# A convolution and quantization stage whose left tap moves to ScalarE and GpSimd, with three output banks and the int16 cast on GpSimd

## The chip, the cores and the metric

The kernel runs as one program on 8 cores of one Trainium2 chip. The time is the device time of the slowest core, in microseconds. Engines: PE is TensorE (PEld its weight loads), DVE VectorE, ACT ScalarE, POOL GpSimd, SP the queue that issues most DMAs. Lines such as L1107 are lines of the kernel before.

## The reference, cut to what matters

The whole is a gated state-space layer with a residual and a layer norm, then a feed-forward layer with quantized activations and ternary weights, again with a residual and a layer norm. The change lies in the second:

```python
def act_quant(x):
    scale = 127.0 / jnp.clip(jnp.max(jnp.abs(x), axis=-1, keepdims=True), 1e-05)
    return jnp.clip(jnp.round(x * scale), -128, 127) / scale

h = bit_linear(x, w1)                                 # 1024 -> 4096
h = depthwise_conv1d(h.transpose(0, 2, 1), conv_w, conv_b)   # 3 taps along the tokens
h = h.transpose(0, 2, 1)
h = jax.nn.silu(h)
return bit_linear(h, w2)                              # 4096 -> 1024
```

`bit_linear` quantizes its input per token and its weights to -1, 0, 1. After it the kernel computes `_layernorm(x + ffn)`. Each core holds 2048 tokens of one sequence.

## The kernel before

The program has two stages. In the first (to about 663 us) the core does the attention-like layer, makes the weights ternary, and normalizes and quantizes the residual row tile by row tile (the "ladder"; functions `*_tile`). The second (`*_stage_c`) is the feed-forward layer, and only it is changed.

Stage c works on NG = 8 groups of 256 tokens. A group has NP = 16 steps, and each step makes two of the 32 blocks of 128 hidden channels. Every engine runs a hand-written loop over the same step number i (L = i // 16 is the group, p = i % 16 the step in it); semaphores join them. In a step:

- `pe_m1` (L788): 16 matmuls, two blocks of 128 channels x 258 tokens, into one of two PSUM buffers ps_m1.
- `dve_evict` (L1126): VectorE scales the 516 columns out of PSUM into hpre. It waits for the taps of two steps back, since hpre is double.
- `act_tap` (L1440): ScalarE makes the middle tap with its bias, two activations of 256, into sc_a.
- `dve_conv` (L1107, L1115): VectorE adds the left tap to both halves, then the right tap to both. It does so for the step before (i - 1).
- `act_silu` (L1451, L1455): ScalarE takes SiLU into the ring hact and the absolute value into habs.
- `dve_max` (L1170): VectorE keeps the running maximum over channels, for step i - 2.

When a group's channels are done, its maxima are known: TensorE transposes them (L843) in step MXP = 4 of the next group, VectorE makes the scale columns acol (`dve_mx`, L1136 to L1142), TensorE broadcasts them along a row into the PSUM bank ps_s (L821, step MXP + 1), and in the eight steps of QUANT_AT VectorE multiplies 1024 columns of hact by that row into int16 (`dve_quant`, L1153), reading ps_s, and ScalarE casts them to bf16 into hq_b (`act_cast`, L1462). `pe_m2` (L769) multiplies them with w2, from step M2P = 10 of the next group on: eight matmuls of 512 columns a step, four for each half of 512 outputs. Eight steps give one tile of 128 tokens. The halves lie in the two banks of ps_o; VectorE adds the residual (`dve_o_half`, L1187), ScalarE squares and normalizes (L1469, L1474), and GpSimd makes the small columns between (`pool_stage_c`, a loop over the 16 tiles, L1597 to L1612). GpSimd does nothing else in steady groups. In the first 33 steps (LADDER_STEPS) the ladder's last tiles run beside the loop; GpSimd's share of it (`pool_tile`, with one addition of 128x1024, L1527) ran in its own loop ahead of `pool_stage_c`.

The order of VectorE's calls in a step, which fixes what stands behind a waiting instruction, is this:

```python
            if p == MXP + 1 and 0 <= q < NG:
                dve_mx(v, q)
            if p in QUANT_AT and 0 <= q < NG:
                dve_quant(v, q, QUANT_AT[p])
            if i < NP * NG:
                dve_evict(v, L, p)
            if 1 <= i <= NP * NG:
                dve_conv(v, i - 1)
            if 2 <= i <= NP * NG + 1:
                dve_max(v, *divmod(i - 2, NP))
```

TensorE's order in a step: broadcast (in step 5), first matmuls, second matmuls (the other half of the unit before, then this unit's first half), and, in single steps, the transposes of the maxima and the dequantization rows (L801).

Of the kernel before, what the change touches and what calls it, by code (L numbers as in the profile page):

```python
# [151 lines left out]
def build_nc():  # L152
    nc = bass.Bass("TRN2", target_bir_lowering=False)
# [150 lines left out]
    ps_s = psum(st_c, "ps_s", [128, 512])  # L304
# [501 lines left out]
    def pe_stage_c(pe):  # L806
# [6 lines left out]
        for i in range(M2_STEP + NP * NG + 1):  # L813
            L, p = divmod(i, NP)
            q, u = L - 1, i - M2_STEP
            if p == MXP + 1 and 0 <= q < NG:
                pe.wait_ge(mx_v, 3 * q + 2)
                if q >= 1:
                    pe.wait_ge(q_v, 8 * q)
                for si in range(2):  # L820
                    mm = pe.matmul(ps_s[:, si * 128:(si + 1) * 128],  # L821
# [277 lines left out]
    def dve_conv(v, n):  # L1099
        p = n % NP  # L1100
        for i in range(2):
            m = 2 * p + i
# [3 lines left out]
            v.wait_ge(conv_a, k + 1)
            v.scalar_tensor_tensor(sa, h[:, 0:GW], s_cw[:, m:m + 1], sa, OP.mult, OP.add  # L1107
                                   ).then_inc(conv_c, 1)
        for i in range(2):
            m = 2 * p + i  # L1110
            k = 2 * n + i
            h = hpre[n % 2][:, i * HW:(i + 1) * HW]
            sa = sc_a[n % 2][:, i * GW:(i + 1) * GW]
            v.wait_ge(conv_c, k + 1)
# [30 lines left out]
    def dve_quant(v, q, j):  # L1145
        J = 8 * q + j
        c0 = (J % 12) * 1024
        if j == 0:
            v.wait_ge(s2_bc, q + 1)
        if J >= 2:  # L1150
# [40 lines left out]
    def dve_stage_c(v):  # L1191
# [557 lines left out]
```

## Time and profile before

| | us |
|---|---|
| median of the runs shown (1220.28 to 1221.67) | 1220.97 |
| the profiled execution's own time | 1223.04 |
| its span on the slowest core, core 0 | 1221.4 |
| spans of the eight cores | 1210.3 to 1221.4 |
| busy of that span: PE / DVE / ACT / POOL | 1100.1 / 814.6 / 792.9 / 230.5 |

A busy time is the time in which at least one instruction of the engine is on record; a matmul's record is longer than its share of the pipeline. Idle time of an engine costs only where another waits for it. In the lists of instructions, the mean is that of one record; consecutive records of VectorE and ScalarE overlap a little, so the distance of two starts, not the record, is what an instruction costs in a row.

### The profile page before, as it was taken

What the parts mean: (1) busy time and instruction counts of PE and PEld (TensorE: products, weight loads), DVE (VectorE), ACT (ScalarE), POOL (GpSimd) and SP (SyncE); (2) the same over time, 40 slices, a digit from 0 to 9 for tenths busy, and PEclk for the clock granted to TensorE, in tenths of its full rate; (3) what the DMA queues carried; (4) which work ended last, traced back from release to release, by engine and by line L of the source; (5) the groups of instructions that cost most, each with busy time, mean ns of one, the idle gap of its engine ahead of it and who ended that gap; (6) DMA issues with size and microseconds to landing.
All of it is one profiled execution on the core that took longest, in us unless ns stands there. A gap on an engine that the chain in (4) does not pass through costs nothing.

```text
span 1221.4 us, 26328 instructions; the slowest of 8 cores (1210.3 to 1221.4 us)
## 1 busy us (share of the span) xinstructions
PE 1100.1 (90%) x8620; PEld 844.3 (69%) x8622; DVE 814.6 (67%) x1502; ACT 792.9 (65%) x1248; POOL 230.5 (19%) x375
## 2 busy tenths in 40 slices
PE   5978999999999899899999664889999999999986
PEld 4457888988888788788888443556565656565633
DVE  4237554342526547376663998989898989898950
ACT  4147548586754747548373886978787878787842
POOL 0024012011212535245351110100000000000011
PEclk9899999999999999899999997999999999999999
DMA  8568757677653856676559210112020211201001
GB/s 254 178 218 264 236 191 249 205 238 245 208 181 102 231 179 209 228 209 237 176 171 281 99 41 30 54 44 61 36 61 36 61 36 42 55 30 42 35 35 69
DMA packets 85302, 169.74 MB, mean 139 GB/s; under 512 B 31796, under 2 KB 48855, under 8 KB 85168
## 3 DMA queue, kind: packets, MB, share of 16 engines
q1 hardware_dynamic: 77520, 146.60, 38.3%
q10 hardware_dynamic: 7648, 21.47, 4.9%
q8 instruction: 70, 1.15, 0.4%
q14 instruction: 64, 0.52, 0.1%
HBM read 138.41 MB, written 29.64 MB: 138 GB/s over the span
## 4 chain that ended last, share of the span: by engine, by line
PE 59%; DVE 15%; issue 13%; ACT 8%; DMA 2%; SPq 1%; DVEq 1%; POOL 1%; ACTq 1%; POOLq 0%
PE ps_a L714 11%; PE ps_a L716 11%; PE ps_a L715 11%; PE ps_o L769 8%; PE ps_m L788 7%; DVE sc_a L1107 3%; DVE hpre L1126 3%; DVE rmax L1170 2%; DVE sc_a L1115 2%; ACT sc_a L1440 2%; PE ps_a L684 2%; PE ps_a L685 2%; PE ps_a L686 2%; PE ps_tr L591 1%; DMA stream<-w1t_f 1%
## 5 line engine op out<-in xcount | busy, mean ns | idle before, releaser
L788 PE MATMUL ps_m<-r1qg,w1q 128*128 128x258 bf16 x2048 | 251.8, 277 | 28.4 <-DVE hpre L1126 28.4
L788 PEld LDWEIGHTS ps_m<-r1qg,w1q 128*128 128x128 fp8e4 x2048 | 200.7, 99 | 80.8 <-issue 34.6
L769 PE MATMUL ps_o<-w2q,hq_b 128*128 128x512 fp8e4 x1024 | 241.4, 380 | 13.7 <-DVE o_t L1187 10.6
L769 PEld LDWEIGHTS ps_o<-w2q,hq_b 128*128 128x128 bf16 x1024 | 98.1, 98 | 120.6 <-issue 26.6
L1440 ACT ACTIVATE sc_a<-hpre,s_convb,s_cw 128x256 f32<-128x256 f32 x256 | 139.0, 590 | 56.7 <-DVE hpre L1126 53.6
L714 PE MATMUL ps_a<-X_hi,Wout_hi 128*128 128x256 bf16 (+1 forms) x448 | 124.7, 278 | 13.9 <-DVE X_lo L1081 13.9
L715 PE MATMUL ps_a<-X_lo,Wout_hi 128*128 128x256 bf16 (+1 forms) x448 | 124.5, 278 | 0.0
L716 PE MATMUL ps_a<-X_hi,Wout_lo 128*128 128x256 bf16 (+1 forms) x448 | 124.3, 277 | 0.0
L715 PE MATMUL ps_a<-X_lo,Win_hi 128*128 128x256 bf16 (+1 forms) x448 | 122.1, 272 | 0.0
L714 PE MATMUL ps_a<-pB_h,WD_hi 128*128 128x256 bf16 (+1 forms) x448 | 122.0, 272 | 0.0
L715 PE MATMUL ps_a<-pB_l,WD_hi 128*128 128x256 bf16 (+1 forms) x448 | 122.0, 272 | 0.0
L714 PE MATMUL ps_a<-X_hi,Win_hi 128*128 128x256 bf16 (+1 forms) x448 | 121.9, 272 | 0.0
L716 PE MATMUL ps_a<-X_hi,Win_lo 128*128 128x256 bf16 (+1 forms) x448 | 121.7, 272 | 0.0
L716 PE MATMUL ps_a<-pB_h,WD_lo 128*128 128x256 bf16 (+1 forms) x448 | 121.6, 271 | 0.0
L1107 DVE SCALAR_TENSOR_TENSOR sc_a<-hpre,s_cw,sc_a 128x256 f32<-128x256 f32 x256 | 115.5, 490 | 0.9 <-ACT sc_a L1440 0.8
L1115 DVE SCALAR_TENSOR_TENSOR sc_a<-hpre,s_cw,sc_a 128x256 f32<-128x256 f32 x256 | 111.7, 476 | 0.3
L1088 DVE SCALAR_TENSOR_TENSOR zS<-ps_a,s_boutc,zS 128x256 f32<-128x256 f32 (+1 forms) x64 | 30.4, 483 | 117.1 <-PE ps_a L716 107.9
L1451 ACT ACTIVATE hact<-sc_a 128x512 f32<-128x512 f32 x128 | 79.9, 624 | 35.1 <-DVE sc_a L1115 34.3
L1126 DVE SCALAR_TENSOR_TENSOR hpre<-ps_m,dqs 128x516 f32<-128x516 f32 x128 | 88.1, 688 | 21.0 <-PE ps_m L788 20.2
L1455 ACT ACTIVATE habs<-hact 128x512 f32<-128x512 f32 x128 | 80.6, 630 | 19.5 <-ACT hact L1451 1.3
L1588 POOL CAST tb<-tk 128x1024 fp8e4<-128x1024 int16 x64 | 75.6, 1182 | 91.2 <-DVE tk L1031 66.3
L1153 DVE SCALAR_TENSOR_TENSOR hq_i<-hact,ps_s 128x1024 int16<-128x1024 f32 x64 | 77.4, 1213 | 10.0 <-PE ps_s L821 8.8
(173 smaller groups left out, 2073.6 us busy)
## 6 DMA issues: line engine op xcount, KB each, us to landing
stream<-w1t_f SPq DMA_DIRECT2D x64, 512.0 KB, 6.2
stream<-w2t_f SPq DMA_DIRECT2D x64, 512.0 KB, 4.7
stream<-xo_fm SPq DMA_DIRECT2D x16, 520.0 KB, 5.6
stream<-xq_fm SPq DMA_DIRECT2D x16, 520.0 KB, 4.8
xtm<-x_tm ACTq DMA_DIRECT2D x16, 512.0 KB
r_hbm<-ab ACTq DMA_DIRECT2D x16, 512.0 KB
o_t<-r_hbm SPq DMA_DIRECT2D x16, 512.0 KB, 3.2
out_tm<-o_t SPq DMA_DIRECT2D x16, 512.0 KB, 2.6
```

The lines of the kernel that those rows point to most:

```text
L714: pe.matmul(od, W_hi[ph][:, wc:wc + 128], mh, start=(k == 0), stop=False)
L715: pe.matmul(od, W_hi[ph][:, wc:wc + 128], ml, start=False, stop=False)
L716: mm = pe.matmul(od, W_lo[ph][:, wc:wc + 128], mh, start=False, stop=(k == 7 and ph != 1))
L769: mm = pe.matmul(ps_o[:, nh * 512:(nh + 1) * 512], hq_b[g % 2][:, c * GW + si * 128:c * GW + si * 128 + 128], w2q[:, c * H + nh * 512:c * ...
L788: mm = pe.matmul(ps_m1[n % 2][:, i * 512:i * 512 + HW], w1q[:, c * DH + m * 128:c * DH + m * 128 + 128], r1qg[L % 2][:, c * RQW + 1:c * RQ ...
L1107: v.scalar_tensor_tensor(sa, h[:, 0:GW], s_cw[:, m:m + 1], sa, OP.mult, OP.add).then_inc(conv_c, 1)
L1115: v.scalar_tensor_tensor(sa, h[:, 2:2 + GW], s_cw[:, 64 + m:65 + m], sa, OP.mult, OP.add).then_inc(conv_d, 1)
L1126: v.scalar_tensor_tensor(hpre[n % 2][:].rearrange("p (c t) -> p c t", c=2), ps_m1[n % 2][:].rearrange("p (c t) -> p c t", c=2)[:, :, 0:HW] ...
L1153: v.scalar_tensor_tensor(hq_i[J % 2][:].rearrange("p (c t) -> p c t", c=4), hact[:, c0:c0 + 1024].rearrange("p (c t) -> p c t", c=4), 1.0, ...
L1440: a.activation(sc_a[n % 2][:, i * GW:(i + 1) * GW], hpre[n % 2][:, i * HW + 1:i * HW + 1 + GW], AF.Identity, bias=s_convb[:, m:m + 1], sca ...
L1451: a.activation(hact[:, c0:c0 + 2 * GW], sc_a[n % 2][:], AF.Silu).then_inc(conv_s, 1)
L1455: a.activation(habs[n % 2][:], hact[:, c0:c0 + 2 * GW], AF.Abs).then_inc(h_abs, 1)
```

## The change

1. In steps where `act_left(n)` holds (12 of 16 in groups 1 to 7, 4 of 16 in group 0), the left tap is no longer VectorE's. ScalarE makes it as two more activations into t_left, and GpSimd adds it to sc_a in one addition of 128x512 (`pool_left`). VectorE's right tap waits for that addition.
2. The cast of the quantized columns to bf16 moves from ScalarE to GpSimd (`pool_cast`).
3. The broadcast scale goes to a spare part of ps_t, behind the step's first matmuls, and ScalarE copies it to s2row in SBUF (`act_row`). The quantization reads s2row.
4. The bank ps_s becomes ps_o2: output halves rotate over three banks, and TensorE waits for the half three back.
5. VectorE's order in a step becomes eviction, scale columns, maximum, taps, quantization. MXP is 3, and the quantizing steps are 6, 7, 8, 11 to 15.
6. GpSimd's loop in stage c is now by steps: left addition, cast, output columns, ladder. The last norm of a tile comes one step later. A DMA scratch area of GpSimd is set to 1024 bytes.

The diff, cut to its core:

```diff
-MXP = 4
+MXP = 3
 DQP = 10
-QUANT_AT = {5: 0, 6: 1, 8: 2, 9: 3, 11: 4, 12: 5, 14: 6, 15: 7}
+QUANT_AT = {6: 0, 7: 1, 8: 2, 11: 3, 12: 4, 13: 5, 14: 6, 15: 7}
-NSTEP = M2_STEP + NP * NG + 3
+NSTEP = M2_STEP + NP * NG + 4
+def act_left(n):
+    return n % 4 == 2 if n < NP else n % 4 != 0
+def acts_before(n):
+    return sum(act_left(k) for k in range(n))
-    nc = bass.Bass("TRN2", target_bir_lowering=False)
+    nc = bass.Bass("TRN2", target_bir_lowering=False, dynamic_dma_scratch_size=1024)
+    s2row = at("tern", "s2row", [128, GW])
+    t_left = [at("tern", f"t_left{i}", [128, 2 * GW]) for i in range(2)]
-    ps_s = psum(st_c, "ps_s", [128, 512])
+    ps_o2 = psum(st_c, "ps_o2", [128, 512])
+    ps_oh = [ps_o[:, 0:512], ps_o[:, 512:1024], ps_o2[:]]
...
-        if k == 0 and tn >= 1:
-            pe.wait_ge(o_ev, 2 * (tn - 1) + nh + 1)
+        half = 2 * tn + nh
+        if k == 0 and half >= 3:
+            pe.wait_ge(o_ev, half - 2)
...
-            if p == MXP + 1 and 0 <= q < NG:
+            if L < NG:
+                pe_m1(pe, L, p)
+            if p == MXP + 2 and 0 <= q < NG:
                 pe.wait_ge(mx_v, 3 * q + 2)
-                if q >= 1:
-                    pe.wait_ge(q_v, 8 * q)
                 for si in range(2):
-                    mm = pe.matmul(ps_s[:, si * 128:(si + 1) * 128],
+                    mm = pe.matmul(ps_t[:, GW + si * 128:GW + (si + 1) * 128],
...
     def dve_conv(v, n):
         p = n % NP
+        if act_left(n):
+            v.wait_ge(left_g, acts_before(n) + 1)
+        else:
...
-            ps_s[:, None, 0:GW].to_broadcast([128, 4, GW]),
+            s2row[:, None, :].to_broadcast([128, 4, GW]),
...
+            if i < NP * NG:
+                dve_evict(v, L, p)
             if p == MXP + 1 and 0 <= q < NG:
                 dve_mx(v, q)
+            if 2 <= i <= NP * NG + 1:
+                dve_max(v, *divmod(i - 2, NP))
+            if 1 <= i <= NP * NG:
+                dve_conv(v, i - 1)
             if p in QUANT_AT and 0 <= q < NG:
                 dve_quant(v, q, QUANT_AT[p])
-            if i < NP * NG:
-                dve_evict(v, L, p)
-            if 1 <= i <= NP * NG:
-                dve_conv(v, i - 1)
-            if 2 <= i <= NP * NG + 1:
-                dve_max(v, *divmod(i - 2, NP))
...
+        if act_left(n):
+            k = acts_before(n)
+            if k >= 2:
+                a.wait_ge(left_g, k - 1)
+            for i in range(2):
+                m = 2 * p + i
+                a.activation(t_left[k % 2][:, i * GW:(i + 1) * GW],
+                             hpre[n % 2][:, i * HW:i * HW + GW], AF.Copy,
+                             scale=s_cw[:, m:m + 1]).then_inc(left_a, 1)
...
+    def act_row(a, q):
+        a.wait_ge(s2_bc, q + 1)
+        if q >= 1:
+            a.wait_ge(q_v, 8 * q)
+        a.activation(s2row[:], ps_t[:, GW:2 * GW], AF.Copy).then_inc(s2_cp, 1)
...
-            tn, r = divmod(i - M2_STEP - 10, 8)
+            tn, r = divmod(i - M2_STEP - 11, 8)
             if r == 0 and 0 <= tn < 2 * NG:
                 act_o_norm(a, tn)
...
+    def pool_left(gp, n):
+        k = acts_before(n)
+        gp.wait_ge(conv_a, 2 * n + 2)
+        gp.wait_ge(left_a, 2 * k + 2)
+        gp.tensor_tensor(sc_a[n % 2][:], sc_a[n % 2][:], t_left[k % 2][:], op=OP.add
+                         ).then_inc(left_g, 1)
+    def pool_cast(gp, q, j):
+        J = 8 * q + j
+        gp.wait_ge(q_v, J + 1)
+        if q >= 2 and j == 0:
+            gp.wait_ge(m2_mm, 4 * (q - 1))
+        gp.tensor_copy(hq_b[q % 2][:, j * 1024:(j + 1) * 1024], hq_i[J % 2][:]
+                       ).then_inc(q_cast, 1)
...
     def pool_stage_c(gp):
-        for tn in range(2 * NG):
...
+        for i in range(NSTEP):
+            L, p = divmod(i, NP)
+            if i < NP * NG and act_left(i):
+                pool_left(gp, i)
+            if p in QUANT_AT and 1 <= L <= NG:
+                pool_cast(gp, L - 1, QUANT_AT[p])
+            tn, r = divmod(i - M2_STEP - 9, 8)
+            if r == 0 and 0 <= tn < 2 * NG:
+                pool_o_mean(gp, tn)
+            tn, r = divmod(i - M2_STEP - 10, 8)
+            if r == 0 and 0 <= tn < 2 * NG:
+                pool_o_scale(gp, tn)
+            if i < LADDER_STEPS:
+                pool_tile(gp, NSLOT + i)
```

VectorE's order, step 12 of a steady group. In the kernel before, hpre is what the eviction writes, sc_a the sum of the taps, rmax the maximum, hq_i the int16 result:

```order
L1153 SCALAR_TENSOR_TENSOR hq_i_135<-hact,ps_s 128x1024
L1126 SCALAR_TENSOR_TENSOR hpre_124<-ps_m_0,dqs_137 128x516
L1107 SCALAR_TENSOR_TENSOR sc_a_127<-hpre_125,s_cw,sc_a_127 128x256 x2
L1115 SCALAR_TENSOR_TENSOR sc_a_127<-hpre_125,s_cw,sc_a_127 128x256 x2
L1170 TENSOR_TENSOR rmax_130<-rmax_130,habs_128 128x512
```

In the changed kernel, the same step 12 and step 13, whose taps are those of step 12, where VectorE keeps the left one:

```order
L1146 SCALAR_TENSOR_TENSOR hpre_124<-ps_m_0,dqs_140 128x516
L1190 TENSOR_TENSOR rmax_130<-rmax_130,habs_128 128x512
L1133 SCALAR_TENSOR_TENSOR sc_a_127<-hpre_125,s_cw,sc_a_127 128x256 x2
L1173 SCALAR_TENSOR_TENSOR hq_i_137<-hact,s2row 128x1024
L1146 SCALAR_TENSOR_TENSOR hpre_125<-ps_m_1,dqs_140 128x516
L1190 TENSOR_TENSOR rmax_130<-rmax_130,habs_129 128x512
L1125 SCALAR_TENSOR_TENSOR sc_a_126<-hpre_124,s_cw,sc_a_126 128x256 x2
L1133 SCALAR_TENSOR_TENSOR sc_a_126<-hpre_124,s_cw,sc_a_126 128x256 x2
L1173 SCALAR_TENSOR_TENSOR hq_i_138<-hact,s2row 128x1024
```

The pair of left taps is gone from step 12, the quantization stands last and reads s2row, and the maximum stands ahead of the taps.

GpSimd's order, steady groups. In the kernel before, one tile's columns, with nothing between them and the next tile's:

```order
L1597 TENSOR_TENSOR tcl_54<-tcl_54 128x1
L1599 TENSOR_SCALAR tcl_54<-tcl_54 128x1
L1602 TENSOR_TENSOR tcl_54<-tcl_54 128x1
L1604 TENSOR_SCALAR tcl_54<-tcl_54 128x1
L1607 TENSOR_TENSOR tcl_54<-tcl_54 128x1
L1610 TENSOR_TENSOR tcl_54<-tcl_54,s_mhalf 128x1
L1612 TENSOR_TENSOR tcl_54<-tcl_54 128x1
```

In the changed kernel, steps 11 to 13 of a group (sc_a with t_left is the addition, hq_b the cast):

```order
L1625 TENSOR_TENSOR sc_a_127<-sc_a_127,t_left_133 128x512
L1633 CAST hq_b_135<-hq_i_138 128x1024
L1641 TENSOR_TENSOR tcl_55<-tcl_55 128x1
L1643 TENSOR_SCALAR tcl_55<-tcl_55 128x1
L1646 TENSOR_TENSOR tcl_55<-tcl_55 128x1
L1633 CAST hq_b_135<-hq_i_137 128x1024
L1651 TENSOR_SCALAR tcl_55<-tcl_55 128x1
L1654 TENSOR_TENSOR tcl_55<-tcl_55 128x1
L1657 TENSOR_TENSOR tcl_55<-tcl_55,s_mhalf 128x1
L1659 TENSOR_TENSOR tcl_55<-tcl_55 128x1
L1625 TENSOR_TENSOR sc_a_127<-sc_a_127,t_left_134 128x512
L1633 CAST hq_b_135<-hq_i_138 128x1024
```

Between two tiles' columns there are now up to two instructions a step, in the order addition, cast.

TensorE's order around the scale of a group, in the kernel before (ps_t with rmax are the transposes, ps_s the broadcast):

```order
L788 MATMUL ps_m_0<-r1qg_123,w1q 128x258 x16
L769 MATMUL ps_o<-w2q,hq_b_133 128x512 x8
L843 MATMUL ps_t<-s_idf,rmax 128x128 x2
L821 MATMUL ps_s<-s_idf,acol_52 128x128 x2
L788 MATMUL ps_m_1<-r1qg_123,w1q 128x258 x16
L769 MATMUL ps_o<-w2q,hq_b_133 128x512 x8
```

and in the changed kernel:

```order
L805 MATMUL ps_m_1<-r1qg_123,w1q 128x258 x16
L786 MATMUL ps_o<-w2q,hq_b_136 128x512 x8
L859 MATMUL ps_t<-s_idf,rmax 128x128 x2
L805 MATMUL ps_m_0<-r1qg_123,w1q 128x258 x16
L786 MATMUL ps_o<-w2q,hq_b_136 128x512 x8
L805 MATMUL ps_m_1<-r1qg_123,w1q 128x258 x16
L839 MATMUL ps_t<-s_idf,acol_52 128x128 x2
L786 MATMUL ps_o<-w2q,hq_b_136 128x512 x8
```

The transposes stand one step earlier, and between them and the broadcast there are now two batches of the first matmuls and one of the second.

## Rows read from the trace of the kernel before

**Rows 1.** Cores, spans and granted clock
```profile
core 0: 1221.4 us, clock 0.980
```

**Rows 2.** Windows of the feed-forward stage: us, PE, PEld, DVE, ACT, POOL busy, clock, DMA share, GB/s
```profile
791.10:1159.10 368.00, 345.56 (x2343) 229.10 (x2341) 344.92 (x697) 286.96 (x471) 29.36 (x84) 1.00 0.14 44
663.50:791.10 127.60, 85.05 (x657) 63.94 (x658) 116.57 (x225) 96.69 (x156) 17.10 (x32) 0.93 0.24 72
1159.10:1221.40 62.30, 47.90 (x221) 21.07 (x218) 22.22 (x42) 23.11 (x29) 7.02 (x28) 0.97 0.15 59
```

**Rows 3.** Timeline of TensorE in a steady group: start us, us, then the instruction
```profile
904.21 1.94 PE L788 MATMUL ps_m<-r1qg,w1q 128*128 128x258 bf16 x16
...
907.71 1.49 PE L788 MATMUL ps_m<-r1qg,w1q 128*128 128x258 bf16 x12
```

**Rows 4.** Timeline of VectorE at the end of a group, same columns
```profile
1096.61 1.22 DVE L1153 SCALAR_TENSOR_TENSOR hq_i<-hact,ps_s 128x1024 int16<-128x1024 f32 x1
1097.74 0.69 DVE L1126 SCALAR_TENSOR_TENSOR hpre<-ps_m,dqs 128x516 f32<-128x516 f32 x1
1098.35 0.87 DVE L1107 SCALAR_TENSOR_TENSOR sc_a<-hpre,s_cw,sc_a 128x256 f32<-128x256 f32 x2
1099.13 0.88 DVE L1115 SCALAR_TENSOR_TENSOR sc_a<-hpre,s_cw,sc_a 128x256 f32<-128x256 f32 x2
1099.92 0.69 DVE L1170 TENSOR_TENSOR rmax<-rmax,habs 128x512 f32<-128x512 f32 x1
1100.53 0.69 DVE L1126 SCALAR_TENSOR_TENSOR hpre<-ps_m,dqs 128x516 f32<-128x516 f32 x1
```

**Rows 5.** Waits in one steady group, 1038.83 to 1100.53: us, times, longest
```profile
PE ps_s L821 <- DVE acol L1142: 2.3, 1, 2.3
...
PE ps_o L769 <- DVE o_t L1187: 1.1, 3, 0.6
```

**Rows 6.** Timeline of ScalarE in a steady step
```profile
906.79 1.08 ACT L1440 ACTIVATE sc_a<-hpre,s_convb,s_cw 128x256 f32<-128x256 f32 x2
907.77 0.61 ACT L1451 ACTIVATE hact<-sc_a 128x512 f32<-128x512 f32 x1
908.53 0.63 ACT L1455 ACTIVATE habs<-hact 128x512 f32<-128x512 f32 x1
```

**Rows 7.** Groups of instructions in that group: busy us, mean ns, idle before
```profile
L1462 ACT ACTIVATE hq_b<-hq_i 128x1024 bf16<-128x1024 int16 x8 | 8.3, 1040 | 0.0
...
L1602 POOL TENSOR_TENSOR tcl<-tcl 128x1 f32<-128x1 f32 x2 | 0.4, 204 | 0.3
```

**Rows 8.** Timeline of VectorE and GpSimd during GpSimd's large addition
```profile
696.05 2.36 POOL L1527 TENSOR_TENSOR xtm<-xtm,s_betb 128x1024 f32<-128x1024 f32 x1
...
696.27 2.82 DVE L1107 SCALAR_TENSOR_TENSOR sc_a<-hpre,s_cw,sc_a 128x256 f32<-128x256 f32 x2
```

**Rows 9.** The casts of line L1588: ns min/median/max
```profile
L1588 POOL CAST tb<-tk x64: 1032/1042/1903, 383.4 to 634.7; 128x1024 fp8e4<-128x1024 int16 x64
```

**Rows 10.** Timeline of VectorE and GpSimd around a cast
```profile
484.59 0.41 DVE L1081 TENSOR_TENSOR X_lo<-yf,X_hi 128x256 bf16<-128x256 f32 x1
...
485.53 1.28 DVE L1009 SCALAR_TENSOR_TENSOR t_s<-t_s,lc,xtm 128x1024 f32<-128x1024 f32 x1
...
485.81 1.90 POOL L1588 CAST tb<-tk 128x1024 fp8e4<-128x1024 int16 x1 [1.43 <-DVE tk L1031]
...
486.73 1.25 DVE L1081 TENSOR_TENSOR X_lo<-yf,X_hi 128x256 bf16<-128x256 f32 x1
```

**Rows 11.** The same around another cast
```profile
407.78 1.85 POOL L1588 CAST tb<-tk 128x1024 fp8e4<-128x1024 int16 x1 [1.54 <-DVE tk L1031]
...
408.65 1.28 DVE L1002 SCALAR_TENSOR_TENSOR t_s<-ps_tr,mv,s_gamb 128x1024 f32<-128x1024 f32 x1
```

**Rows 12.** Waits of TensorE, second group, 721 to 803
```profile
PE ps_s L821 <- DVE acol L1142: 11.0, 1, 11.0
```

**Rows 13.** Waits in the tail, 1159.1 to the end
```profile
PE ps_o L769 <- DVE o_t L1187: 2.5, 3, 1.5
```

More of the change, by code:

```diff
@@ L368, in build_nc @@
     conv_a = sem("conv_a")
+    left_a = sem("left_a")
+    left_g = sem("left_g")
     conv_c = sem("conv_c")
@@ L1100, in dve_conv @@
         p = n % NP
+        if act_left(n):
+            v.wait_ge(left_g, acts_before(n) + 1)
+        else:
+            v.wait_ge(conv_a, 2 * n + 2)
+            for i in range(2):
+                m = 2 * p + i
+                h = hpre[n % 2][:, i * HW:(i + 1) * HW]
+                sa = sc_a[n % 2][:, i * GW:(i + 1) * GW]
+                v.scalar_tensor_tensor(sa, h[:, 0:GW], s_cw[:, m:m + 1], sa, OP.mult, OP.add
+                                       ).then_inc(conv_c, 1)
         for i in range(2):
             m = 2 * p + i
-            k = 2 * n + i
             h = hpre[n % 2][:, i * HW:(i + 1) * HW]
             sa = sc_a[n % 2][:, i * GW:(i + 1) * GW]
[L1106 to L1114, printed above, removed]
+            if not act_left(n):
+                v.wait_ge(conv_c, 2 * (n - acts_before(n)) + i + 1)
             v.scalar_tensor_tensor(sa, h[:, 2:2 + GW], s_cw[:, 64 + m:65 + m], sa, OP.mult,
@@ L1496, in act_stage_c @@
                 act_silu(a, i - 1)
-            if p in QUANT_AT and 0 <= q < NG:
-                act_cast(a, q, QUANT_AT[p])
+            if p == MXP + 2 and 0 <= q < NG:
+                act_row(a, q)
             tn, r = divmod(i - M2_STEP - 9, 8)
@@ L1573, in pool_tile, with pool_unit @@
                              op=OP.mult).then_inc(lad_g, 1)
+    def pool_unit(gp, slot):
+        u = tern_at(slot - 1)
+        if u and u[0] == "t2":
+            k = (u[1] - 1) * NU + u[2]
+            wait_used(gp, *u)
+            if k >= 4:
+                gp.wait_ge(tb_st[k % 4], 16 * (k // 4))
+            gp.tensor_copy(tb[k % 4][:], tk[k % 2][:], saturate=False
+                           ).then_inc(t2_cast, 1)
     def pool_stage_b(gp):
@@ L1579, in pool_stage_b @@
         gp.wait_ge(c_late, 16 * NLATE)
-        for slot in range(LOOP_SLOT, NSLOT + LADDER_STEPS):
+        for slot in range(LOOP_SLOT, NSLOT):
             pool_tile(gp, slot)
-            u = tern_at(slot - 1)
-            if u and u[0] == "t2":
-                k = (u[1] - 1) * NU + u[2]
-                wait_used(gp, *u)
-                if k >= 4:
-                    gp.wait_ge(tb_st[k % 4], 16 * (k // 4))
-                gp.tensor_copy(tb[k % 4][:], tk[k % 2][:], saturate=False
-                               ).then_inc(t2_cast, 1)
```

69 lines of the change are left out of this document (35 added, 34 removed).

## The prediction

> **What bounds the kernel now.** I read the cores first: the metric is the slowest core's time, and that is core 0 [rows 1]. Then the stages by window [rows 2]. The change lies wholly in the feed-forward stage, which begins near 663 us, in four parts: two groups of 16 steps with the last norms beside them (127.6 us), six steady groups (368.0 us, 61.3 each), and a tail of 62.3 us in which TensorE has only the second matmul left. In the six groups TensorE is busy 345.6 us and VectorE 344.9 us: 57.6 and 57.5 per group. Neither fills the 61.3, so they take turns at being late.
>
> Their own paces say where. TensorE's batch of 16 matmuls starts at 904.21 and again at 907.71 [rows 3]: 3.50 us for a step in which nothing is waited for. VectorE's pieces come from consecutive starts [rows 4]: eviction 0.61, two left taps 0.78, two right taps 0.79, maximum 0.61, quantization 1.13. So a VectorE step is 2.79 us, and 3.92 us with a quantization. In the eight quantizing steps VectorE is too slow for TensorE, in the other eight it is not. The rest of the 61.3 is waits of TensorE: 2.3 us on the scale columns and 1.1 us on a free output bank in one group [rows 5]. ScalarE (287.0 of 368.0) and GpSimd (29.4) have room [rows 2].
>
> **The change, part by part, for one steady group.**
>
> Left tap: 12 steps of 16 lose two VectorE instructions at 0.39, 9.4 us. VectorE's own work falls from 57.5 to 48.1 us. ScalarE gets 24 activations at 0.49 (two taps start at 906.79, the next instruction at 907.77 [rows 6]), 11.8 us, loses eight casts (1.04 each [rows 7]), 8.3 us, and gets one small copy of a row, at most 0.5. That is 47.8 + 4.0 = 51.8 us a group: beside TensorE's 57.6 not the bound, but in a step with a left tap it is 0.98 + 0.98 + 0.76 + 0.63 = 3.35 us [rows 6], close to the 3.50.
>
> GpSimd gets 12 additions of 128x512 and eight casts of 128x1024. Its addition of 128x1024 takes 2.36 us [rows 8] and one of 128x1 about 0.20 [rows 7], so half the length is estimated at 0.20 + 1.08 = 1.28 us (bounds: 1.18 by halving, 2.36 by not halving at all). Its cast of int16 to fp8 takes 1.04 us [rows 9]; I take that for bf16. With 4.9 us of small columns GpSimd is then busy 15.4 + 8.3 + 4.9 = 28.6 us of 57.6. By busy time alone all four engines fit, and the group would fall to TensorE's 57.6.
>
> But GpSimd and VectorE do not run freely beside each other. During GpSimd's 2.36 us addition VectorE's pair of left taps took 2.82 us instead of 0.87 [rows 8]: 1.95 us lost, so the addition keeps VectorE out for about 2.17 of its 2.36 us. The converse is there too [rows 10]: a cast issued at 485.81 waited until VectorE's L1009 was through at 486.81, ended at 487.71, and VectorE's next instruction took 1.25 us, where its like at 484.59 took 0.41. So a waiting GpSimd gets its turn at the next boundary, and VectorE loses some 0.85 to 0.9 us per cast. An instruction of VectorE that reads PSUM is not stopped: L1002 took its ordinary 1.28 us from 408.65 on while the cast of 407.78, which ended at 409.63, stood beside it [rows 11]. I therefore count a hold of 1.1 us for each addition (2.17 halved) and 0.9 for each cast, against all VectorE pieces with two SBUF inputs: taps, maximum, and now the quantization, whose scale moves from PSUM (ps_s) to SBUF (s2row). The eviction reads ps_m and stays free: 0.61 us a step can lie beside GpSimd.
>
> The Trainium skill, "SBUF — State Buffer", section "Who interferes with whom", says the same and more: a VectorE instruction with two SBUF inputs blocks against a GpSimd instruction that reads SBUF, for the whole instruction, and one with a single SBUF input does not. This case's trace agrees for taps, subtractions and PSUM readers [rows 8, 10, 11]; no row shows it for a quantization that reads s2row. By the rule the copy into SBUF makes the quantization a new collider, and the sum is the one below; if it did not collide, the case is that of the first rival.
>
> The eight quantizing steps (6 to 8, 11 to 15): VectorE's own work is 8 x 3.14 + 0.78 for the one pair of left taps still there (of step 12, done in step 13) = 25.9 us. GpSimd's holds are 6 x 1.1 + 8 x 0.9 = 13.8 us, of which 8 x 0.61 = 4.9 can hide beside evictions. Together 34.8 us, where TensorE needs 28.0. The other eight steps: at TensorE's pace 57.6 - 28.0 = 29.6 us; at VectorE's own pace 48.1 - 25.9 = 22.2, plus six additions that stick out 0.5 each behind an eviction, 25.2 us. So a group takes between 34.8 + 25.2 = 60.0 and 34.8 + 29.6 = 64.4 us. With every hold colliding it is 48.1 + 20.4 = 68.5; with none 57.6. I take 64.4, because two things keep VectorE from catching up in the other eight steps: the maximum now stands ahead of the taps, so VectorE stands until ScalarE has done the absolute value two steps back, and ScalarE itself needs up to 3.35 us a step there. Against 61.3 that is +3.1, and six groups give +18.6 us.
>
> The two waits of TensorE go: the broadcast now stands behind the step's first batch, and three banks leave room for two halves. That gain is inside the 57.6 already, and what is late next is VectorE.
>
> First two groups (127.6 us, VectorE busy 116.6 [rows 2]): 16 steps lose their left taps, -12.5 us. The second group gets the quantization collisions and both get additions: 4 x 0.5 in the first, between 11.9 (8.9 + 6 x 0.5) and 20.4 in the second, say 16, +18. TensorE's wait of 11.0 us on the scale columns there [rows 12] goes; VectorE used most of it for its own backlog and the last norm, so I count what is beyond a step's batch and a half, -4. Sum about +1.5, taken as 0 (from -8 to +7).
>
> Tail: TensorE waits 2.5 us there on output banks [rows 13]; three banks remove it. The left addition of the last step lengthens the way to the last maximum by 1.3 us, but the transposes have some 6 us of matmuls ahead of them. -2.5 us. The norm placed a step later follows the same waits: 0. The smaller scratch of the DMAs: 0, no DMA is issued by GpSimd.
>
> **Sum.** The profiled execution took 1223.04 us, 2.1 above the median of the runs shown. 1223.0 + 18.6 + 0 - 2.5 = 1239.1, less 2.1: 1237 us, 1.3% slower.
>
> **The rivals.**
> First, the port does not decide. If quantizations are not stopped, GpSimd's 2.0 us of holds in a step fit beside 0.61 + 1.13 us of VectorE, the quantizing steps need 25.9 + 1.6 = 27.5 us, and TensorE's pace holds: six groups at 57.6 (-22.4), the first two -8, the tail -2.5: 1188 us. For it: busy times leave room everywhere. Against it: instructions of these kinds were stopped there [rows 8, 10].
> Second, VectorE catches up fully: 60.0 a group, -8, tail -2.5: 1210 us. For it: VectorE's plain step is then 2.01 us. Against it: the order of maximum and taps.
> Third, and slower, every hold lands on a tap, a maximum or a quantization instead of an eviction. Place: the quantizing steps; additions come ready 2.8 us after an eviction (0.69 for it, about 2.0 of taps, latencies), when VectorE is in its taps or the quantization. Price 68.5 - 61.3 = 7.2 a group, +43, and +6 in the second group: 1267 us. It decides as soon as fewer than half the holds begin beside an eviction.
> Fourth, the chain through ScalarE is the longer one: eviction, four taps, SiLU, absolute value, maximum, right taps, each with its latency of 0.15. Walking 16 steps with these durations I get 66 to 67 a group: +31, 1249 us.
>
> **How the numbers follow.** Forecast 0.40 (1227 to 1247), first rival 0.15, second 0.18, third 0.14, fourth 0.13. Faster by over 2% (under 1196.6) is nearly all of the first: 0.15. Slower by over 2% (over 1245.4) is the third, the fourth and the forecast's upper edge: 0.35. Within 2%, about what a measurement of this kernel can tell from no change: 0.50. The range is 1192 to 1262: it leaves out most of the first and half of the third.
>
> **What would show it.** After the change: TensorE's wait on acol gone; right taps and maxima with some instructions far over 0.48 and 0.68 us; quantizations with a mean well over 1.22; evictions still 0.69; casts and additions of GpSimd longer than 1.04 and 1.28 where they waited; intervals between evictions near 4.3 in quantizing steps and near 3.6 in the others. The prediction is wrong if the quantization's mean stays at 1.22, or if the six groups come near 57.6 each.

## The result, and the profile after

The changed kernel takes 1268.8 us (median of nine runs) against 1220.6 for the kernel before: a ratio of 1.0399, with a 95% interval of 1.0385 to 1.0413. It is 4% slower. The forecast was 1237 with a range up to 1262, so it had the direction and missed the size. Ratios, here and below, leave disturbed executions out, and the times beside them are medians that would move by under 1 us without such executions.

The windows of the changed kernel's slowest core, with the columns of [rows 2], are the first two groups, the six steady groups and the tail:

```profile
660.20:798.70 138.50, 91.09 (x660) 66.75 (x658) 114.37 (x193) 104.62 (x183) 45.84 (x55) 0.90 0.22 66
798.70:1202.60 403.90, 346.64 (x2340) 226.69 (x2337) 356.85 (x554) 300.43 (x571) 196.41 (x203) 1.00 0.13 40
1202.60:1266.20 63.60, 48.13 (x216) 21.02 (x214) 25.68 (x39) 14.80 (x22) 23.42 (x40) 0.93 0.16 58
```

Against [rows 2]: 138.5 for 127.6, 403.9 for 368.0, 63.6 for 62.3. So 35.9 of the 48.1 us lie in the six groups (67.3 each for 61.3), 10.9 in the first two, 1.3 in the tail. (What comes ahead of the feed-forward layer was 3.3 us shorter in this execution, so the two spans differ by 44.8.) TensorE is busy for as long as before; what grew is the time in which it waits. VectorE is busy 356.9 us in the six groups, 12 more than before, though it has 143 records fewer (554 for 697).

Where those microseconds are, in one group of 68.1 us: the groups of instructions (count, busy us, mean ns, idle before):

```profile
L1133 DVE SCALAR_TENSOR_TENSOR sc_a<-hpre,s_cw,sc_a 128x256 f32<-128x256 f32 x32 | 21.5, 711 | 0.0
...
L1625 POOL TENSOR_TENSOR sc_a<-sc_a,t_left 128x512 f32<-128x512 f32 x12 | 17.0, 1417 | 27.5 <-ACT t_left L1469 27.5
L1190 DVE TENSOR_TENSOR rmax<-rmax,habs 128x512 f32<-128x512 f32 x15 | 13.2, 882 | 6.5 <-ACT habs L1483 6.3
...
L1146 DVE SCALAR_TENSOR_TENSOR hpre<-ps_m,dqs 128x516 f32<-128x516 f32 x17 | 11.7, 687 | 0.7 <-DVE sc_a L1133 0.5 <-ACT t_left L1469 0.2
L1173 DVE SCALAR_TENSOR_TENSOR hq_i<-hact,s2row 128x1024 int16<-128x1024 f32 x9 | 10.9, 1213 | 0.0
...
L1633 POOL CAST hq_b<-hq_i 128x1024 bf16<-128x1024 int16 x8 | 9.7, 1210 | 5.8 <-DVE hq_i L1173 5.7
```

The right taps (L1133) take 711 ns on the mean, where one is 478 ns alone; the maxima (L1190) 882 for 684. The evictions (L1146) read PSUM and are what they were, 687 ns. The quantizations (L1173) stay at 1213 here. The timeline of VectorE and GpSimd in quantizing steps shows why the one group is stretched:

```profile
1032.34 1.04 POOL L1633 CAST hq_b<-hq_i 128x1024 bf16<-128x1024 int16 x1
...
1032.45 1.47 DVE L1190 TENSOR_TENSOR rmax<-rmax,habs 128x512 f32<-128x512 f32 x1 [1.25 <-ACT habs L1483]
...
1033.85 1.91 DVE L1133 SCALAR_TENSOR_TENSOR sc_a<-hpre,s_cw,sc_a 128x256 f32<-128x256 f32 x2
...
1034.21 1.26 POOL L1625 TENSOR_TENSOR sc_a<-sc_a,t_left 128x512 f32<-128x512 f32 x1 [0.83 <-ACT t_left L1469]
1035.68 1.21 DVE L1173 SCALAR_TENSOR_TENSOR hq_i<-hact,s2row 128x1024 int16<-128x1024 f32 x1
```

A maximum issued 0.11 us after a cast takes 1.47 us. The pair of right taps runs 1.91 us for 0.87, since the addition of 1034.21 comes in at the boundary of the pair and holds its second instruction back: 1.04 us lost, where I had counted 1.1.

The waits of the same group, with the columns of [rows 5]:

```profile
ACT hact L1479 <- DVE sc_a L1133: 13.8, 10, 2.5
...
DVE rmax L1190 <- ACT habs L1483: 6.3, 8, 1.6
...
PE ps_o L786 <- POOL hq_b L1633: 4.5, 4, 1.8
PE ps_o L786 <- DVE o_t L1207: 3.4, 2, 2.0
```

TensorE's wait on the scale columns, 2.3 us in [rows 5], is gone. New are 6.3 us in which VectorE stands in front of the maximum for the absolute value, 4.5 us in which TensorE stands for the cast, and the wait on an output half has grown to 3.4 us, with three banks. How VectorE comes to stand is in the timeline of a quiet step:

```profile
1015.03 0.69 DVE L1146 SCALAR_TENSOR_TENSOR hpre<-ps_m,dqs 128x516 f32<-128x516 f32 x1
1015.50 0.63 ACT L1483 ACTIVATE habs<-hact 128x512 f32<-128x512 f32 x1
...
1016.31 0.69 DVE L1190 TENSOR_TENSOR rmax<-rmax,habs 128x512 f32<-128x512 f32 x1 [0.58 <-ACT habs L1483]
1016.91 0.87 DVE L1133 SCALAR_TENSOR_TENSOR sc_a<-hpre,s_cw,sc_a 128x256 f32<-128x256 f32 x2
```

The eviction is through at 1015.72, the absolute value at 1016.13, the maximum starts at 1016.31, and only then the taps, on which ScalarE's next SiLU waits.

### The profile page after: what moved, and what is told of

It is laid out like the page before. It is cut to its first block, busy times and chain, and to the rows that moved or that the text cites. A ratio compares the mean times of both kernels' runs of the same rounds, so it can differ in the third digit from the quotient of the medians.

```text
span 1266.2 us, 26521 instructions; the slowest of 8 cores (1259.3 to 1266.2 us)
## 1 busy us (share of the span) xinstructions
PE 1107.6 (87%) x8622; PEld 845.3 (67%) x8622; DVE 826.2 (65%) x1326; ACT 805.7 (64%) x1368; POOL 442.0 (35%) x527
## 4 chain that ended last, share of the span: by engine, by line
PE 46%; ACT 17%; issue 16%; DVE 15%; POOL 1%; DMA 1%; ACTq 1%; SPq 1%; DVEq 1%; POOLq 0%
PE ps_a L730 11%; PE ps_a L731 11%; PE ps_a L732 11%; DVE sc_a L1133 8%; ACT hact L1479 4%; ACT sc_a L1459 3%; PE ps_o L786 2%; DVE hpre L1146 2%; ACT habs L1483 2%; ACT t_left L1469 2%; DVE rmax L1190 2%; DVE sc_a L1125 2%; PE ps_a L700 2%; PE ps_a L701 1%; PE ps_a L702 1%
## 5 line engine op out<-in xcount | busy, mean ns | idle before, releaser
L786 PE MATMUL ps_o<-w2q,hq_b 128*128 128x512 fp8e4 x1024 | 245.8, 382 | 58.5 <-POOL hq_b L1633 36.2
L805 PE MATMUL ps_m<-r1qg,w1q 128*128 128x258 bf16 x2048 | 255.3, 279 | 44.7 <-DVE hpre L1146 44.7
L1625 POOL TENSOR_TENSOR sc_a<-sc_a,t_left 128x512 f32<-128x512 f32 x88 | 126.3, 1435 | 239.6 <-ACT t_left L1469 239.6
L1133 DVE SCALAR_TENSOR_TENSOR sc_a<-hpre,s_cw,sc_a 128x256 f32<-128x256 f32 x256 | 162.4, 674 | 0.1
L1190 DVE TENSOR_TENSOR rmax<-rmax,habs 128x512 f32<-128x512 f32 x120 | 108.8, 907 | 55.9 <-ACT habs L1483 53.6
L731 PE MATMUL ps_a<-X_lo,Win_hi 128*128 128x256 bf16 (+1 forms) x448 | 122.0, 272 | 0.0
L730 PE MATMUL ps_a<-pB_h,WD_hi 128*128 128x256 bf16 (+1 forms) x448 | 122.0, 272 | 0.0
L1633 POOL CAST hq_b<-hq_i 128x1024 bf16<-128x1024 int16 x64 | 77.6, 1214 | 52.8 <-DVE hq_i L1173 52.2
L1146 DVE SCALAR_TENSOR_TENSOR hpre<-ps_m,dqs 128x516 f32<-128x516 f32 x128 | 88.0, 688 | 11.0 <-PE ps_m L805 4.6
```

The lines of the kernel that those rows point to most:

```text
L730: pe.matmul(od, W_hi[ph][:, wc:wc + 128], mh, start=(k == 0), stop=False)
L731: pe.matmul(od, W_hi[ph][:, wc:wc + 128], ml, start=False, stop=False)
L786: mm = pe.matmul(ps_oh[half % 3], hq_b[g % 2][:, c * GW + si * 128:c * GW + si * 128 + 128], w2q[:, c * H + nh * 512:c * H + nh * 512 + 51 ...
L805: mm = pe.matmul(ps_m1[n % 2][:, i * 512:i * 512 + HW], w1q[:, c * DH + m * 128:c * DH + m * 128 + 128], r1qg[L % 2][:, c * RQW + 1:c * RQ ...
L1133: v.scalar_tensor_tensor(sa, h[:, 2:2 + GW], s_cw[:, 64 + m:65 + m], sa, OP.mult, OP.add).then_inc(conv_d, 1)
L1146: v.scalar_tensor_tensor(hpre[n % 2][:].rearrange("p (c t) -> p c t", c=2), ps_m1[n % 2][:].rearrange("p (c t) -> p c t", c=2)[:, :, 0:HW] ...
```

## The experiments

Each is an edit of the changed kernel, except the last but one. The forecast had two causes in it that the profile after cannot part: A, the order (the maximum ahead of the taps), and B, the port: instructions of VectorE and GpSimd that hold one another up.

**1. The maximum behind the taps.**

```diff
-            if 2 <= i <= NP * NG + 1:
-                dve_max(v, *divmod(i - 2, NP))
             if 1 <= i <= NP * NG:
                 dve_conv(v, i - 1)
+            if 2 <= i <= NP * NG + 1:
+                dve_max(v, *divmod(i - 2, NP))
```

> The changed kernel (1268.8 us) with VectorE's maximum put back behind the taps, as before the change. Theory A, the order: VectorE stands 6.4 us a group in front of the maximum because the absolute value two steps back is late, and cannot catch up; put back, most of it goes: 1235 (1225 to 1245). Theory B, the port: the 11.4 us a group by which taps and maxima are stretched beside GpSimd stay, and VectorE's standing only moves to another instruction: 1262 or more.

Measured: 1229.6 us, ratio 1.0069 (1.0046 to 1.0091). Theory A's time. Two lines of order are worth 39 of the 48 us. VectorE and GpSimd still collide; the lines of one group (63.5 us), and then a stretch of its timeline:

```profile
L1133 DVE SCALAR_TENSOR_TENSOR sc_a<-hpre,s_cw,sc_a 128x256 f32<-128x256 f32 x32 | 17.5, 587 | 6.5 <-POOL sc_a L1625 6.5
...
L1173 DVE SCALAR_TENSOR_TENSOR hq_i<-hact,s2row 128x1024 int16<-128x1024 f32 x9 | 13.1, 1451 | 0.0
```

```profile
942.83 1.57 POOL L1625 TENSOR_TENSOR sc_a<-sc_a,t_left 128x512 f32<-128x512 f32 x1 [0.83 <-ACT t_left L1469]
...
943.20 2.29 DVE L1173 SCALAR_TENSOR_TENSOR hq_i<-hact,s2row 128x1024 int16<-128x1024 f32 x1
```

Here the quantization, which reads s2row, has a mean of 1451 ns for 1213, and the timeline shows why: one that an addition meets at its start takes 2.29 us. That is the row that the kernel before could not show. By the Trainium skill, "SBUF — State Buffer", section "Who interferes with whom", a second SBUF input makes an instruction of VectorE contend with a GpSimd instruction that reads SBUF, and this trace agrees.

**2. The left tap back on VectorE.** The cast stays on GpSimd, the maximum ahead of the taps.

```diff
 def act_left(n):
-    return n % 4 == 2 if n < NP else n % 4 != 0
+    return False
```

> The changed kernel without the left-tap part (VectorE makes all left taps; cast on GpSimd, three banks, order and the row in SBUF stay). It gives the share of that part. Theory B, the port: 12 holds of 1.1 us a group go, VectorE's own work rises by 9.4: 1235 to 1245. Theory A, the order: ScalarE's step falls from 3.35 to 2.4 us, so the absolute value is early and the standing in front of the maximum goes as well: 1225 to 1235.

Measured: ratio 1.0425 (1.0395 to 1.0456), 1271 us. A miss for both theories (1225 to 1245): without the left part the kernel is no faster, and within the noise no slower. As long as the order stands, the part pays for itself.

**3. An addition that reads nothing.** The left tap is missing from the sum in those steps.

```diff
-        gp.tensor_tensor(sc_a[n % 2][:], sc_a[n % 2][:], t_left[k % 2][:], op=OP.add
-                         ).then_inc(left_g, 1)
+        gp.memset(t_left[k % 2][:], 0.0).then_inc(left_m, 1)
+        gp.wait_ge(left_m, k + 1)
+        gp.memset(t_left[k % 2][:], 0.0).then_inc(left_g, 1)
```

> The changed kernel, but GpSimd's left addition is replaced by two memsets of t_left, which read nothing in SBUF (the left tap is left out of the sum in those steps); all waits stay, one between the memsets is added. Theory B, the port: if it is GpSimd's reading that stops VectorE, taps beside a memset take 0.48 us again, and with some 8 us a group less the time is 1225 to 1240. Theory A, the waits: if it is the way from ScalarE over GpSimd to VectorE that costs, nothing changes much as long as the two memsets take about as long as the addition (1.27 us): 1255 to 1269.

Measured: ratio 1.0042 (1.0027 to 1.0058), 1225 us. The lines of one group, taps and second memset:

```profile
L1134 DVE SCALAR_TENSOR_TENSOR sc_a<-hpre,s_cw,sc_a 128x256 f32<-128x256 f32 x32 | 14.7, 499 | 0.0
...
L1628 POOL MEMSET t_left<- 128x512 f32 x12 | 6.3, 524 | 1.7 <-POOL t_left L1626 0.4
```

Two memsets of 524 ns and the wait between them take about as long as the addition's 1.27 us, so the way over GpSimd is as long as before. Yet the taps are back at 499 ns from 711, the group falls from 68.1 to 61.3, and the kernel by 43 us. (The maxima stay at 869 ns; the casts are still there.) It is the reading of SBUF on GpSimd, and not the wait for it, that stretches the taps. The same section of the Trainium skill says that a VectorE instruction with two SBUF inputs doesn't contend with a GpSimd one that only writes SBUF, and this trace agrees. Theory B is real as well, and the two are not a sum: 39 and 43 us do not fit into 48.

**4. Neither part: cast on ScalarE, left tap on VectorE.** Banks, late broadcast, s2row and the new order stay. Beside `act_left` as above:

```diff
+            if p in QUANT_AT and 0 <= q < NG:
+                act_cast(a, q, QUANT_AT[p])
...
-            if p in QUANT_AT and 1 <= L <= NG:
-                pool_cast(gp, L - 1, QUANT_AT[p])
```

> The changed kernel with both moved parts undone: no left tap on ScalarE and GpSimd, cast on ScalarE behind the absolute value. What stays is the three banks, the broadcast behind the first matmuls, the row in SBUF and VectorE's new order. If the port is what costs, this is faster than the kernel before (1220.6), since TensorE's waits on scale columns and banks go (3.4 us a group, 2.5 in the tail): 1197 to 1208. If VectorE's new order costs by itself, 1215 to 1235.

Measured: ratio 1.0291 (1.0269 to 1.0314), 1256 us. With no large instruction on GpSimd at all it is 2.9% slower than the kernel before, and slower than either range expected of it. That was the surprise, and the timeline of a quiet step without the parts shows the mechanism (VectorE and ScalarE):

```profile
971.45 0.63 ACT L1479 ACTIVATE hact<-sc_a 128x512 f32<-128x512 f32 x1 [0.72 <-DVE sc_a L1133]
...
971.83 0.69 DVE L1146 SCALAR_TENSOR_TENSOR hpre<-ps_m,dqs 128x516 f32<-128x516 f32 x1
...
972.23 0.63 ACT L1483 ACTIVATE habs<-hact 128x512 f32<-128x512 f32 x1
...
973.02 0.69 DVE L1190 TENSOR_TENSOR rmax<-rmax,habs 128x512 f32<-128x512 f32 x1 [0.50 <-ACT habs L1483]
...
973.63 0.87 DVE L1125 SCALAR_TENSOR_TENSOR sc_a<-hpre,s_cw,sc_a 128x256 f32<-128x256 f32 x2
...
974.43 0.87 DVE L1133 SCALAR_TENSOR_TENSOR sc_a<-hpre,s_cw,sc_a 128x256 f32<-128x256 f32 x2
...
975.89 0.69 DVE L1146 SCALAR_TENSOR_TENSOR hpre<-ps_m,dqs 128x516 f32<-128x516 f32 x1
```

It is a loop with one turn a step. The right taps end, ScalarE's SiLU starts at 971.45, its absolute value ends at 972.86, the maximum starts at 973.02, the taps follow it at 973.63 and end at 975.30; the next SiLU can then start. From eviction to eviction 4.06 us, for a VectorE that has 3.46 us of work in it: 2.79 as in every step, and 0.67 of an output half that stands between the taps and the next eviction (row left out). The turn from SiLU to SiLU is 4.05 us as well, where TensorE's step is 3.50 [rows 3]. Before the change the maximum stood behind the taps, so SiLU and absolute value ran beside the taps of the next step.

The changed kernel has the same loop, and there its length depends on what stands in it. ScalarE's SiLUs in the two stretches of its timeline shown above:

```profile
1014.75 0.61 ACT L1479 ACTIVATE hact<-sc_a 128x512 f32<-128x512 f32 x1
...
1017.99 0.63 ACT L1479 ACTIVATE hact<-sc_a 128x512 f32<-128x512 f32 x1
...
1030.88 0.62 ACT L1479 ACTIVATE hact<-sc_a 128x512 f32<-128x512 f32 x1
...
1035.96 0.63 ACT L1479 ACTIVATE hact<-sc_a 128x512 f32<-128x512 f32 x1 [1.90 <-DVE sc_a L1133]
```

With the left tap moved and nothing of GpSimd holding VectorE up, a turn takes 3.24 us, less than TensorE's step. The turn with the stretched maximum and the stretched taps takes 5.08. Of the 1.84 between the two, 0.78 are what the maximum lost beside the cast and 1.04 what the taps lost beside the addition: a hold on a maximum or a tap goes into the loop at its full length. That is why order and port are not a sum. The order makes the holds count, and without holds a turn whose left tap is moved fits under TensorE's step.

**5 to 8. The same four combinations with the maximum behind the taps, and the memset.**

> Both moved parts undone and the maximum behind the taps: what stays is three banks, the late broadcast with its row in SBUF, and the quantization as the last call of VectorE's step. Theory A, the order of maximum and taps was all that cost in the run without the parts (1255.7): 1198 to 1210, faster than before by TensorE's two waits. Theory C, the quantization at the end of the step makes the cast late for the second matmuls (TensorE waited 4.3 to 4.8 us a group for hq_b in three variants, never in a steady group of the kernel before): 1212 to 1228.

> Left tap on ScalarE and GpSimd, cast back on ScalarE, maximum behind the taps (with the cast on GpSimd: 1229.6). Theory B, the port: eight holds of 0.9 us a group go, so 1205 to 1220. Against it ScalarE: it then has 51.8 + 7.8 = about 60 us a group, more than TensorE's 57.6; if that binds, 1230 to 1245.

> Left taps all on VectorE, cast on GpSimd, maximum behind the taps. VectorE's own work is 57.5 us a group and the casts' holds 7.2, of which part lies beside evictions. Port theory: slower than the run with the left part (1229.6), 1235 to 1250; if casts on GpSimd cost nothing because each falls beside the next eviction, 1205 to 1220.

> The run with the maximum behind the taps (1229.6), with GpSimd's left addition replaced by two memsets that read no SBUF (the left tap is left out of the sum in those steps). If the additions' port time is still what costs: 1200 to 1212. If the late cast is what is left, TensorE still waits for hq_b and the time stays above 1218.

Together with one more corner of the maximum ahead of the taps,

> The changed kernel with only the cast put back on ScalarE (the maximum still ahead of the taps): the missing corner of the square of parts, for which the others are 1255.7 (neither), 1271.3 (cast), 1268.8 (both). If the parts cost the same with either order, 1255.7 + 16 = 1272; if the left part buys back part of the order's cost by its two fewer VectorE instructions ahead of the SiLU, as the pair 1271.3 and 1268.8 says, 1250 to 1256.

this gives the square of the two parts in both orders, as ratios to the kernel before (half widths of the intervals 0.001 to 0.003):

| | maximum ahead (as changed) | maximum behind |
|---|---|---|
| neither part | 1.0291 | 0.9721 (1188.5 us) |
| left tap over ScalarE and GpSimd | 1.0159 | 0.9861 (1204.9 us) |
| cast on GpSimd | 1.0425 | 0.9952 (1215.6 us) |
| both | 1.0399 | 1.0069 (1229.6 us) |
| both, addition as memsets | 1.0042 | 0.9784 (1195.2 us) |

In the right-hand column the parts nearly add: the left tap costs 16.4 us, the cast 27.1, both 41.0. In the left-hand column the left part gains 16 us by itself (1.0159 for 1.0291), as the loop gets two VectorE instructions shorter, and the cast costs 16. The corner fell below both numbers expected of it.

Against what was expected of the other four: with neither part the time is 10 us below theory A's range, as the third bank is worth more than was counted (run 10). With the left tap alone it lies at the lower edge of the port's range, and a ScalarE that binds at 1230 or more falls. With the cast alone 1215.6 lies in the range of "casts cost nothing", yet they cost 27 us: the base had been put too high, and the number is no support for that reading. With the memset it is 5 us below the range of the port.

The kernel with neither part is the fastest of all, 2.8% faster than the one before (0.9695 to 0.9747). Its steady group:

```profile
900.40:958.10 57.70, 57.39 (x398) 38.79 (x396) 57.32 (x118) 48.72 (x81) 6.71 (x14) 1.00 0.18 52
```

57.7 us, with TensorE and VectorE both busy 57.4 and 57.3: the bound that the forecast had named (57.6), reached without the parts that were to make room for it. Over all six groups TensorE waits 1.4 us for a cast, so theory C falls.

What the cast costs is one row each in the run with the cast alone:

```profile
940.49 0.68 DVE L1146 SCALAR_TENSOR_TENSOR hpre<-ps_m,dqs 128x516 f32<-128x516 f32 x1
940.70 1.04 POOL L1633 CAST hq_b<-hq_i 128x1024 bf16<-128x1024 int16 x1 [3.34 <-DVE hq_i L1173]
941.09 1.31 DVE L1125 SCALAR_TENSOR_TENSOR sc_a<-hpre,s_cw,sc_a 128x256 f32<-128x256 f32 x2
...
942.33 0.87 DVE L1133 SCALAR_TENSOR_TENSOR sc_a<-hpre,s_cw,sc_a 128x256 f32<-128x256 f32 x2
...
944.86 0.68 DVE L1146 SCALAR_TENSOR_TENSOR hpre<-ps_m,dqs 128x516 f32<-128x516 f32 x1
```

The cast starts beside the eviction, which it does not stop, and its last 0.44 us stand on the first left tap (1.31 for 0.87). The step is 4.37 us for the 3.93 of the fastest kernel, eight times a group: 3.5 us, and the groups are 61.4 for 57.7. The six groups of the two kernels, the cast alone first:

```profile
789.60:1153.50 363.90, 344.52 (x2334) 226.33 (x2331) 361.55 (x696) 248.48 (x428) 86.19 (x131) 1.00 0.15 44
```

```profile
784.60:1127.60 343.00, 340.86 (x2347) 229.69 (x2344) 340.39 (x697) 289.26 (x475) 39.24 (x84) 1.00 0.15 46
```

VectorE is busy 21 us more and the groups are 21 us longer. Of the other 6 us of the cast, 4.7 lie in the tail (64.1 for 59.4), where TensorE waits 6.7 us for casts, and 1.2 in the first two groups.

What the left tap costs alone is another thing; the taps of the run with the left part alone:

```profile
L1133 DVE SCALAR_TENSOR_TENSOR sc_a<-hpre,s_cw,sc_a 128x256 f32<-128x256 f32 x32 | 14.0, 480 | 8.1 <-POOL sc_a L1635 7.9
```

```profile
912.50:971.90 59.40, 57.93 (x402) 39.12 (x400) 49.17 (x95) 56.78 (x105) 21.15 (x27) 1.00 0.18 51
```

They are not stretched (480 ns, the second fence is the group's window), but VectorE stands 7.9 us a group for the addition to come. ScalarE is busy 56.8 of the group's 59.4 us there. That is a wait on the way over ScalarE and GpSimd, and not the port. The six groups are 350.0 us for 343.0, so 7 of its 16 us lie there; whether ScalarE's own work or the way over GpSimd sets them, no run separates. With the memset in place of the addition and the cast on GpSimd too, 34 us go (1195.2 for 1229.6), so together with the casts it is the reading again.

**9. The kernel before with the maximum ahead of the taps,** and nothing else:

```diff
-            if 1 <= i <= NP * NG:
-                dve_conv(v, i - 1)
             if 2 <= i <= NP * NG + 1:
                 dve_max(v, *divmod(i - 2, NP))
+            if 1 <= i <= NP * NG:
+                dve_conv(v, i - 1)
```

> The kernel before with one edit: the maximum ahead of the taps. If that order costs by itself, it shows without any other part: with the 67 us that it costs on top of 1188.5, less what TensorE's own waits hide, 1255 to 1290. If it only costs together with the new places of quantization and broadcast, 1218 to 1230.

Measured: ratio 1.0567 (1.0545 to 1.0588), 1292 us, just above the 1255 to 1290 expected if the order costs by itself. The order costs 69 us by itself. In one group of 71.2 us:

```profile
DVE rmax L1170 <- ACT habs L1455: 5.5, 7, 1.4
PE ps_o L769 <- DVE o_t L1187: 5.4, 3, 3.4
```

The granted clock of its six groups is 0.96, where that of the kernel before is 1.00, so a part of the 69 us may be TensorE at the lower clock. It is not what makes the order dear: in the kernel with neither part, at a clock of 0.99, the same two lines cost 50 us of the six groups (393.2 for 343.0), and here 52.5 (420.5 for 368.0).

**10. Two output banks in the fastest kernel.**

```diff
-        if k == 0 and half >= 3:
-            pe.wait_ge(o_ev, half - 2)
+        if k == 0 and half >= 2:
+            pe.wait_ge(o_ev, half - 1)
...
-            mm = pe.matmul(ps_oh[half % 3],
+            mm = pe.matmul(ps_oh[half % 2],
```

> The fastest run so far (1188.5) with two output banks again in place of three. By the waits of the kernel before (1.1 to 1.4 us a group on an output bank, 2.5 us in the tail, and 1.6 in the second group): 1197 to 1202. If the third bank gave nothing and all of the 32 us came from the broadcast behind the first matmuls and the places of the quantization: 1188 to 1191.

Measured: 1207.0 us, ratio 0.9873 (0.9858 to 0.9887), above both ranges, so the third bank is worth 18 us, more than the waits of the kernel before (1.1 us a group in [rows 5], 2.5 in the tail). The window of a group with two banks, TensorE's wait for a half over the six groups with two, and its waits in the tail with three:

```profile
903.50:964.10 60.60, 57.92 (x399) 38.68 (x397) 57.73 (x119) 49.03 (x81) 5.51 (x14) 1.00 0.17 48
```

```profile
PE ps_o L786 <- DVE o_t L1207: 16.4, 19, 1.5
```

```profile
PE ps_o L786 <- ACT hq_b L1490: 2.5, 1, 2.5
PE ps_o L786 <- DVE o_t L1207: 1.4, 1, 1.4
```

The groups are 60.6 us with two banks and 57.7 with three. Over the six groups TensorE waits 16.4 us for a half with two banks and never with three, and they take 359.4 us for 343.0: taken together the waits cost their own length, and nothing of it is given back.

## Why the prediction was right and wrong

**The bound before.** Right: TensorE's 57.6 us a group was the floor, and the fastest kernel stands on it.

**The port.** Right in kind and nearly in size: PSUM readers stayed free, a cast lost VectorE 0.44 us beside an eviction and up to 0.8 elsewhere, an addition 1.04. The memset run shows it is the reading. The sizes of GpSimd's work were right too (1.27 us forecast as 1.28, cast 1.04). Where the holds fall was not right: the prediction had named a quantization whose mean stays at 1.22 as a sign of being wrong, and in the changed kernel it stays, at 1213 ns. The quantization does collide, as run 1 shows, but with the maximum first the holds land on right taps (32 of them, 0.23 us each) and maxima (15, 0.20 each), which are in the loop.

**The steady group, 64.4 us.** This is the term that failed: 67.3, or 17 us too little over six groups. The step of it was "I take 64.4, because two things keep VectorE from catching up": the order of maximum and taps stood there as a reason why slack is not used, inside TensorE's pace. So 64.4 was taken as the most that a group could come to with the holds as counted. The runs show the order as a loop with a length of its own, 4.06 us a turn without the parts, and up to 5.08 with GpSimd's holds in it, for TensorE's 3.50. It is worth 69 us in the kernel before by itself and 39 of the 48 here. The fourth rival had this chain through ScalarE, with 66 to 67 a group, and a chance of 0.13. Its 1249 is 20 us low: some 5 in the groups, the rest in the next two terms. The third rival's 1267 lies closest, by luck: it had 68.5 a group from collisions alone, 20.4 us of holds with none beside an eviction, where the taps and maxima of one group are stretched by some 10.4.

**The first two groups, 0.** Measured +10.9. The loop holds there as well. With the maximum behind the taps and all else as changed, the same two groups take 129.1 us for 138.5, and in the fastest kernel 122.0:

```profile
659.30:788.40 129.10, 90.50 (x659) 67.08 (x657) 111.91 (x194) 103.64 (x183) 47.10 (x55) 0.91 0.25 71
```

```profile
662.60:784.60 122.00, 83.98 (x634) 62.12 (x633) 116.00 (x223) 97.63 (x157) 17.41 (x32) 0.94 0.25 73
```

**The tail, -2.5.** Measured +1.3. TensorE still waits there, longer for casts than for output halves:

```profile
PE ps_o L786 <- POOL hq_b L1633: 4.8, 3, 2.5
PE ps_o L786 <- DVE o_t L1207: 2.3, 1, 2.3
```

In the fastest kernel these are 2.5 and 1.4 (above). So the third bank didn't remove the tail's waits.

**The first rival, in which the quantization is not stopped,** fell with run 1 (1451 for 1213 ns). Its 1188 us is the time of the fastest kernel by chance: that kernel has neither addition nor cast on GpSimd.

Open: how much of the left tap's 16 us is ScalarE's own work and how much the way over GpSimd, and how much the lower clock costs in run 9.

## What to carry to other kernels

Ask of every reordering inside a step whether it closes a loop over two engines: an instruction that waits for the other engine's answer to the last step must not stand ahead of the one that the other engine waits for. Busy shares do not show such a loop; the distance of two starts against the sum of the work in between does. When a change has several parts, try each with the others absent: here three banks, a late broadcast and the quantization's new place were worth 2.8%, and two parts and an order turned that into a loss of 4%.

## What I had not expected of the hardware

The third output bank is worth 18.5 us (1207.0 to 1188.5), where TensorE's waits on a bank in the kernel before come to 10.6 (8.1 in the six groups and 2.5 in the tail). The difference is no price of the bank. In those six groups TensorE also waited 13.9 us for the scale columns, and in the kernel with the late broadcast, where that wait is gone, the waits for a bank with two banks are 16.4 us. With three banks the six groups are shorter by just that (343.0 for 359.4). One wait had stood in front of another, and what a wait is worth is read in the kernel in which it is the one that is left.
